# Moving the shared expert's products behind the last routing step, and regrouping the final sum of an adaLN transformer block

## The edit

TensorE's order in the last two batches of routing changes: `prefix` and `earlier_of` of batch 2 come ahead of `spread_inverse(0)`, and those of batch 3, with the counts, ahead of `shared_down(0)` and `spread_inverse(2)`. VectorE's `ungate` waits for both halves of a `spread_inverse`. At the end TensorE sums tiles 0 to 4 and VectorE tiles 5 to 7 (before: the odd tiles and the even ones); ScalarE makes the diagonals of a fifth tile. The last plane's pieces are loaded in the order of batches 3, 2, 0, 1. All gates are on VectorE, by two tiles where both are of one batch, and five stores take the place of eight.

```diff
--- before.py
+++ after.py
@@ -46,8 +46,9 @@
 WIDTHS = (P, P + P // 4, P + P // 2, CAP)
 AHEAD = 2
 WARM, WARM_AGAIN = 4, 2
-SCALED = (0, 2, 4, 6)
-SUMMED = (1, 3, 5, 7)
+SCALED = (5, 6, 7)
+SUMMED = (0, 1, 2, 3, 4)
+LAST_ORDER = (3, 2, 0, 1)
 DIAGS = len(SUMMED) * TOPK
 SPIN = 8
 
@@ -180,7 +181,7 @@
 
 
         diag = [xnT[:, :, :, :].rearrange("p b k t -> p (b k t)")[:, i * TOPK * P:(i + 1) * TOPK * P] for i in range(B)]
-        diag = [d.rearrange("p (k m) -> p k m", k=TOPK) for d in diag]
+        diag = [d.rearrange("p (k m) -> p k m", k=TOPK) for d in diag + [h_tok[:, 0:2, :].rearrange("p n d -> p (n d)")]]
         zeros = xin[:, :, :, :].rearrange("p r h n -> p (r h n)")
 
         beyond = sb("beyond", [P, TILES * TOPK])
@@ -251,7 +252,7 @@
         diag_ready, base_gated = sem("diag_ready"), sem("base_gated")
         plane_loaded = [sem(f"plane_loaded{k}") for k in range(TOPK - 1)]
         last_loaded = [sem(f"last_loaded{b}") for b in range(B)]
-        acc_step, sum_mm, sum_gated, acc_gated = sem("acc_step"), sem("sum_mm"), sem("sum_gated"), sem("acc_gated")
+        acc_step, sum_mm, out_ready = sem("acc_step"), sem("sum_mm"), sem("out_ready")
         stored = sem("stored")
         drop_step, drop_dma, drop_zeroed = sem("drop_step"), sem("drop_dma"), sem("drop_zeroed")
         contrib_reloaded = sem("contrib_reloaded")
@@ -371,7 +372,7 @@
                 if k < TOPK - 1:
                     sp.dma_start(contrib[:, k, :, :], planes[k]).then_inc(plane_loaded[k], 16)
                 else:
-                    for b in range(B):
+                    for b in LAST_ORDER:
                         sp.dma_start(contrib[:, k, NT * b:NT * b + NT, :], contrib_rows[k, b]).then_inc(last_loaded[b], 16)
 
             last_user = E - TOPK
@@ -383,12 +384,10 @@
                 sp.wait_ge(returned[(last_user + k) % XRING], 16 * NH * ((last_user + k) // XRING + 1))
                 load_plane(k)
             out_tiles = out.rearrange("b (n p) d -> (b n) p d", p=P)
-            for b in range(B):
-                sp.wait_ge(sum_gated, b + 1)
-                sp.dma_start(out_tiles[SUMMED[b]], res[:, SUMMED[b], :]).then_inc(stored, 16)
-                sp.wait_ge(acc_gated, b + 1)
-                sp.dma_start(out_tiles[SCALED[b]], res[:, SCALED[b], :]).then_inc(stored, 16)
-            sp.wait_ge(stored, 16 * TILES)
+            for i, (first, n) in enumerate(((6, 2), (5, 1), (4, 1), (0, 2), (2, 2))):
+                sp.wait_ge(out_ready, i + 1)
+                sp.dma_start(out_tiles[first:first + n].rearrange("n p d -> p n d"), res[:, first:first + n, :]).then_inc(stored, 16)
+            sp.wait_ge(stored, 16 * 5)
 
 
 
@@ -626,18 +625,18 @@
             logits_of(2)
             pe.wait_ge(sh_loaded, 48)
             shared_up(0)
-            spread_inverse(0)
             prefix(2)
             earlier_of(2)
+            spread_inverse(0)
             shared_up(1)
             tp_xn(3)
             logits_of(3)
-            spread_inverse(2)
-            shared_down(0)
             prefix(3)
             earlier_of(3)
             pe.wait_ge(earlier_ready, B)
             pe.matmul(counts_out, ones[:, :], earlier[:, B % 2, :], start=True, stop=True).then_inc(counts_mm, 1)
+            shared_down(0)
+            spread_inverse(2)
             shared_down(1)
             shared_up(2)
             shared_up(3)
@@ -739,23 +738,24 @@
 
 
             pe.wait_ge(eo_ready, E)
-            for i, n in enumerate(SUMMED):
-                pe.matmul((b_q, b_k, b_v, b_o)[i][:, 0:D], ident[:, :], res[:, n, :], start=True, stop=False)
+            def total(n):
+                return two((b_q, b_k, b_v)[n // NT])[:, n % NT, :]
+
+            for o, first, n in ((b_q, 0, 2), (b_k, 2, 2), (b_v, 4, 1)):
+                pe.matmul(two(o)[:, 0:n, :], ident[:, :], res[:, first:first + n, :], start=True, stop=False)
             for i in range(SPIN):
                 pe.matmul(b_sim[:, 0:D], ident[:, :], rows[:, 0, 0:D], start=True, stop=True)
 
             pe.wait_ge(diag_ready, DIAGS)
             pe.wait_ge(contrib_ready, 1)
-            for k in range(TOPK):
-                for i, n in enumerate(SUMMED):
-                    if k < TOPK - 1:
-                        pe.wait_ge(plane_loaded[k], 16)
-                    else:
-                        pe.wait_ge(last_loaded[n // NT], 16)
-                    mm = pe.matmul((b_q, b_k, b_v, b_o)[i][:, 0:D], diag[i][:, k, :], contrib[:, k, n, :],
-                                   start=False, stop=(k == TOPK - 1))
-                    if k == TOPK - 1:
-                        mm.then_inc(sum_mm, 1)
+            for k in range(TOPK - 1):
+                pe.wait_ge(plane_loaded[k], 16)
+                for n in SUMMED:
+                    pe.matmul(total(n), diag[n][:, k, :], contrib[:, k, n, :], start=False, stop=False)
+            for n in (4, 0, 1, 2, 3):
+                pe.wait_ge(last_loaded[n // NT], 16)
+                pe.matmul(total(n), diag[n][:, TOPK - 1, :], contrib[:, TOPK - 1, n, :],
+                          start=False, stop=(n != 0 and n != 2)).then_inc(sum_mm, 1)
 
 
         @block.vector
@@ -893,7 +893,7 @@
 
             def ungate(b):
                 js = slice(NT * b, NT * b + NT)
-                dve.wait_ge(inverse_spread, b + 1)
+                dve.wait_ge(inverse_spread, 2 * (b // 2) + 2)
                 dve.wait_ge(centred_done, NT * b + NT)
                 dve.tensor_tensor(res[:, js, :], res[:, js, :], two(b_sim)[:, b % 2, None, :].to_broadcast([P, NT, D]),
                                   ALU.mult).then_inc(base_gated, 1)
@@ -1077,11 +1077,23 @@
             for k in range(TOPK - 1):
                 for i in range(len(SCALED)):
                     add_plane(k, i)
-            for b in range(B):
-                add_plane(TOPK - 1, b)
-                dve.wait_ge(sum_mm, b + 1)
-                dve.tensor_tensor(res[:, SUMMED[b], :], (b_q, b_k, b_v, b_o)[b][:, 0:D], modB[:, b, 3, :],
-                                  ALU.mult).then_inc(sum_gated, 1)
+            def gate(first, n, src):
+                dve.tensor_tensor(res[:, first:first + n, :], src, modB[:, first // NT, 3, None, :].to_broadcast([P, n, D]),
+                                  ALU.mult).then_inc(out_ready, 1)
+
+            add_plane(TOPK - 1, 1)
+            add_plane(TOPK - 1, 2)
+            dve.wait_ge(acc_step, len(SCALED) * (TOPK - 1) + 2)
+            gate(6, 2, res[:, 6:8, :])
+            add_plane(TOPK - 1, 0)
+            dve.wait_ge(acc_step, len(SCALED) * TOPK)
+            gate(5, 1, res[:, 5:6, :])
+            dve.wait_ge(sum_mm, 1)
+            gate(4, 1, two(b_v)[:, 0:1, :])
+            dve.wait_ge(sum_mm, 3)
+            gate(0, 2, two(b_q))
+            dve.wait_ge(sum_mm, 5)
+            gate(2, 2, two(b_k))
 
 
         @block.scalar
@@ -1205,7 +1217,10 @@
             def diagonals(i):
 
                 act_e.wait_ge(wts_ready, 1)
-                act_e.wait_ge(sh_mm, i + 1)
+                if i < B:
+                    act_e.wait_ge(sh_mm, i + 1)
+                else:
+                    act_e.wait_ge(base_ready, 1)
                 for k in range(TOPK):
                     act_e.activation(diag[i][:, k, :], ident[:, :], ACT.Copy,
                                      scale=wts[:, SUMMED[i], k:k + 1]).then_inc(diag_ready, 1)
@@ -1219,7 +1234,7 @@
             shared_silu(2)
             diagonals(0)
             shared_silu(3)
-            for i in range(1, B):
+            for i in range(1, len(SUMMED)):
                 diagonals(i)
 
 
@@ -1390,10 +1405,6 @@
             with pool.Else():
                 fill_dropped()
                 pool.sem_inc(contrib_ready, 1)
-            for b in range(B):
-                pool.wait_ge(acc_step, len(SCALED) * (TOPK - 1) + b + 1)
-                pool.tensor_tensor(res[:, SCALED[b], :], res[:, SCALED[b], :], modB[:, b, 3, :], ALU.mult).then_inc(acc_gated, 1)
-
 
 
 # ---- launch: one core; inputs and outputs as the reference has them ----
```

## What the kernel has to compute

```python
# h: normalised, modulated tokens; gb: gate of the batch
x = _rmsnorm(h, norm_w)
scores = softmax(x @ gate_w.T)
topk_w, topk_ids = top_k(scores, 4); topk_w = topk_w / sum(topk_w)
order = argsort(topk_ids.reshape(-1))
starts = cumsum(counts) - counts
pos = arange(N) - starts[sorted_eid]           # place of a row in its expert's buffer
buf[sorted_eid, pos] = x[tok]                  # dispatch
eo = (silu(buf @ w13_gate) * (buf @ w13_up)) @ w2
routed[tok] += eo[sorted_eid, pos] * topk_w
shared = (silu(x @ shared_gate_w) * (x @ shared_up_w)) @ shared_down_w
out = x_attn + gb * (h + routed + shared)
```

## Baseline

| | |
|---|---|
| median of 3 executions | 188.82 us (188.15 to 188.9) |
| the profiled execution | 187.6 us, span 185.8 us |
| TensorE busy | 151.2 us (81%) |
| VectorE busy | 111.4 us (60%) |
| ScalarE busy | 66.9 us (36%) |
| GpSimd busy | 85.1 us (46%) |
| indirect DMAs that dispatch (L1287) | 32, 1015 ns each |
| granted TensorE clock, mean | 0.95 |

### Profiler output for the unedited kernel

One profiled execution on the slowest core, in us unless ns is written; L12 is line 12 of the kernel. 1 busy time (PEld: TensorE's weight loads), 2 busy tenths in 40 slices (PEclk: granted clock), 3 DMA queues, 4 the chain that ended last, 5 costly groups with the idle time before them and its releaser, 6 DMA issues.

```text
span 185.8 us, 3485 instructions
## 1 busy us (share of the span) xinstructions
PE 151.2 (81%) x898; PEld 125.4 (67%) x898; DVE 111.4 (60%) x370; ACT 66.9 (36%) x151; POOL 85.1 (46%) x104
## 2 busy tenths in 40 slices
PE   7998887888868569982399999999999899696800
PEld 5456776777656457861389989999999789484600
DVE  6246697297998580861115567666687778524740
ACT  4234327235341440791134434454554455000000
POOL 7100000007877787475004757777877765720230
PEclk9999999999999985999569999999999999999995
DMA  5999699999999999952789965755545431299460
GB/s 160 396 376 424 228 381 415 425 385 352 379 374 380 368 309 366 384 183 96 232 221 273 319 215 154 237 154 150 166 151 155 134 126 61 82 366 398 175 227 0
DMA packets 31276, 48.21 MB, mean 259 GB/s; under 512 B 3935, under 2 KB 26245, under 8 KB 29840
## 3 DMA queue, kind: packets, MB, share of 16 engines
q1 hardware_dynamic: 26896, 37.72, 59.9%
q0 software_dynamic: 3792, 8.53, 12.3%
q10 hardware_dynamic: 560, 1.59, 2.3%
HBM read 29.59 MB, written 20.20 MB: 268 GB/s over the span
## 4 chain that ended last, share of the span: by engine, by line
PE 55%; DMA 16%; DVE 8%; issue 7%; ACT 4%; POOL 3%; SPq 1%; POOLq 1%; DVEq 0%; ACTq 0%
PE bank L689 18%; PE bank L700 10%; PE bank L674 6%; DMA contrib<-sb_eo,sb_back_i 5%; DMA sb_modB<-mod_rows 4%; DMA sb_weights<-contrib 3%; POOL slots L1287 2%; PE bank L554 2%; PE bank L547 2%; PE bank L476 2%; DMA mod_rows<-sb_mod 2%; PE bank L517 2%; DMA sb_xin<-slots 1%; DMA slots<-sb_rows,sb_slot_i 1%; PE bank L755 1%
## 5 line engine op out<-in xcount | busy, mean ns | idle before, releaser
L1375 POOL DMA_INDIRECT contrib<-sb_eo,sb_back_i x47 | 45.7, 973 | 31.2 <-DVE sb_back_i L1029 18.8
L1287 POOL DMA_INDIRECT slots<-sb_rows,sb_slot_i x32 | 32.5, 1015 | 49.1 <-issue 46.2
L689 PE MATMUL bank<-sb_xT,sb_weights 128*128 128x128 f32 (+3 forms) x256 | 39.6, 299 | 0.9 <-DVE sb_act L1034 0.5
L689 PEld LDWEIGHTS bank<-sb_xT,sb_weights 128*128 128x128 f32 x256 | 35.1, 195 | 2.2 <-issue 2.0
L1229 ACT ACTIVATE sb_xT<-bank 128x512 f32<-128x512 f32 x32 | 19.1, 597 | 25.4 <-PE bank L674 25.4
L700 PE MATMUL bank<-sb_weights,sb_act 128*128 128x256 f32 x94 | 25.9, 383 | 0.7 <-DVE sb_act L1034 0.6
L1034 DVE TENSOR_TENSOR sb_act<-sb_g_act,bank 128x256 f32<-128x256 f32 x32 | 13.5, 421 | 18.9 <-ACT sb_g_act L1234 18.0
L1039 DVE COPY sb_eo<-bank 128x512 f32<-128x512 f32 x32 | 21.8, 680 | 0.0
L674 PE MATMUL bank<-sb_ident,sb_xin 128*128 128x128 f32 x94 | 16.3, 287 | 6.4 <-DMA sb_xin<-slots 6.4
L674 PEld LDWEIGHTS bank<-sb_ident,sb_xin 128*128 128x128 f32 x94 | 13.0, 149 | 9.7 <-issue 6.8
L1234 ACT ACTIVATE sb_g_act<-bank 128x256 f32<-128x256 f32 x32 | 12.3, 384 | 17.5 <-PE bank L689 16.7
(11 more groups left out here) (151 smaller groups left out, 234.3 us busy)
## 6 DMA issues: line engine op xcount, KB each, us to landing
slots<-sb_xin SPq DMA_DIRECT2D x8, 1056.0 KB, 11.5
sb_weights<-in_L_ffn_w_dram SPq DMA_DIRECT2D x32, 256.0 KB, 5.3
sb_xin<-slots SPq DMA_DIRECT2D x16, 264.0 KB, 3.7
sb_weights<-in_L_ffn_w_dram SPq DMA_DIRECT2D x32, 128.0 KB, 6.0
sb_weights<-contrib SPq DMA_DIRECT2D x3, 1024.0 KB, 5.8
sb_xin<-slots SPq DMA_DIRECT2D x16, 132.0 KB, 2.3
sb_modB<-mod_rows SPq DMA_DIRECT2D x4, 512.0 KB, 13.3
sb_res<-in_L_attn_x_dram SPq DMA_DIRECT2D x4, 256.0 KB, 8.9
```

Of the source, the lines that this page charges most:

```text
L689: mm = pe.matmul(two((b_q, b_k)[u % 2])[:, i, 0:width], w13_sb[:, e, k, i * I:(i + 1) * I], xT[:, u % 2, k, 0:width], start=(k == 0), stop ...
L1287: pool.indirect_dma_start(slots_dram, bass.IndirectOffsetOnAxis(ap=slot_i[:, j, k:k + 1], axis=0), rows[:, j, :], None, bounds_check=E * C ...
L1375: pool.indirect_dma_start(contrib_dram, bass.IndirectOffsetOnAxis(ap=back_i[:, r, h:h + 1], axis=0), eo[:, r, h, :], None, bounds_check=la ...
```

## Forecast, written ahead of the run

The prediction took GpSimd's dispatch to bound the middle, and the last sums, gates and stores the end. Gains of 2.57 and 0.7 us made 3.3 us: 188.82 - 3.3 = 185.5 us, range 184.2 to 187.0 us.

## Timing with the edit

The kernel now needs 4.4% less time.

The kernel after takes 180.15 us (median of 4, 179.87 to 180.8), the one before 188.54 us beside it: a ratio of 0.956, 95% interval 0.9523 to 0.9597. It is 8.4 us faster; 3.3 us were forecast.

What follows compares the result with a forecast made beforehand.

Steps and rivals of the forecast that it cites:

- GpSimd's wait for the last batch's slots goes: Dispatch before the experts: with earlier prefix sums, the 2.88 us wait shrinks to the usual 0.31 gap, gaining 2.57 us.
- The moved products have time until the experts start: TensorE before the experts: the products moved back fit in its idle time of over 6 us there.
- The expert stage keeps the shift: Experts, after dispatch: the stage was expected to keep the 2.57 us gained in the dispatch.
- the last store goes out 0.9 us earlier relative to the planes: Kernel end: regrouped sums and gates issue the last store 0.9 us earlier; double bytes cost 0.2 us, leaving 0.7.
- The sum, 3.3 us: Whole kernel: 2.57 us from the dispatch plus 0.7 us at the end, taking 188.82 to 185.5 us.
- The strongest danger: Experts' first products: TensorE's low clock lasts 4 us longer, giving 189.5 us; slower by over 0.5% had chance 0.03.

Runs made afterwards that it cites:

- the placing alone: Kernel before with the prefix sums of the last two batches moved ahead in TensorE's order, nothing else: 185.37 us, ratio 0.9813.
- the late wait: Kernel after with one more wait, without work, at the end of GpSimd's program until VectorE's last gate is done: 185.43 us, ratio 0.9823.

## Afterwards

### Why the prediction was wrong

The main cause of the 8.4 us is at the end: GpSimd closes its program with a drain of 6.5 to 6.6 us, and the kernel before kept GpSimd busy with gates until 179.05 us of its span, so that this drain, and not the output stores, ended the kernel at 185.8 us, 4.7 us after the stores had landed. With GpSimd's gates moved to VectorE and nothing else changed, the ratio is 0.972, 5.2 us faster. With the whole change, and one wait put at the end of GpSimd's program that does no work, the kernel takes 185.43 us in place of 180.15. The second cause is the earlier prefix sums: alone they give a ratio of 0.981 (0.973 to 0.989), about 3.5 us. The two single gains, 3.5 us (2.0 to 5.0) and 5.2 us (4.1 to 6.3), add up to 8.7, near the 8.3 of the ratio 0.956. Their intervals overlap, so which of the two is the larger is read from the traces: 4.3 us at the drain, behind the stores, and 2.3 us up to the third plane's landing.

Point by point:

- *In the middle, GpSimd's wait for the last batch's slots goes, worth 2.57 us.* Right in mechanism, and in the pair of traces in size too: first to last dispatch issue shrank by 2.58 us (43.64 to 41.06). It is a low figure for the old order: in two other runs with that order GpSimd waited 3.83 and 4.37 us, and putting the old order back into the kernel after cost some 4 us.
- *The moved products have time until the experts start.* Right: the last base was added at 84.4 us, the experts started at 88.65. TensorE was then idle for 4.95 us in place of 6.38.
- *The expert stage keeps the shift.* Right for this pair: from the first transposes to the third plane it takes 81.7 us before and 81.9 after. With the placing alone it took 80.8 us.
- *At the end, the last store goes out 0.9 us earlier relative to the planes, and 0.2 us is lost to its size, so 0.7 us is gained.* Right for the stores: 8.3 us from plane to landing became 7.6. That it fits so well is in part luck: the last store went out 1.1 us earlier and lost 0.4 us, two small misses that cancel.
- *The sum, 3.3 us, is the gain of the kernel.* **This is the step that failed.** The sum stopped at the last store and took its landing for the end. In the profile before, stores issued at 179.21 landed by 181.1, but the span ended at 185.8, and the chain of waits closed not with a store but with GpSimd's queue on the line of the kernel's outermost block. Asking what filled the 4.7 us would have shown the drain, and with it a term of 4.3 us (4.7 before, 0.4 after) that the move of the gates removes. 3.0 us at the stores and 4.3 us behind them are the 7.3 us between the two spans. The medians differ by 1.1 us more than that, as the profiled execution before, 187.6 us, was itself 0.9 us quicker than its median, and the one after, 180.37 us, 0.2 us slower.
- *The strongest danger, a longer stretch at TensorE's low clock when the experts start.* It came in part, and cost little. The first expert's products took 2.49 us in both, and the clock was back at 1.00, 2.4 GHz, from 96 us on in both; but the experts started 2.5 us earlier in the kernel after, so counted from their first transposes the low clock lasted some 6.0 us there and 4.6 us before (windows of half a microsecond). The whole stage was 0.2 us longer, against the 4 us that this danger was priced at.

The range, 184.2 to 187.0 us, holds the time of the kernel with the placing alone (185.0 to 185.4 us); it had no room for the drain.

### What to carry to other kernels

Follow the chain of waits to the end of the span, not to the last store, and look at the closing instructions of each engine; where the end lies some us behind the last landing, ask which engine finished its program last. An engine with a long closing drain should finish early: in this kernel four gates of 0.72 us on GpSimd cost 4.3 us at the end, though VectorE did the same gates in 0.42 us each. The Trainium skill's page "GPSIMD Engine Reference" (section "Engine selection") advises VectorE for elementwise work, as GpSimd takes about twice as long with two inputs; the trace agrees nearly (0.72 beside 0.42 us, 1.7 times), but the larger price here was where the work stood. And a step on which a queued engine waits should stand in the program's order directly behind what it needs; work with time to spare goes behind it.

### What the runs showed of the hardware

GpSimd's closing drain took 7,313 ns in the two kernels where its last gate started with it, of which some 6.5 us remained behind the gate; 6,528 ns behind a mere wait; and 6,607, 6,608 and 6,608 ns where GpSimd's last work was an indirect DMA. TensorE's took 1,205 to 2,027 ns, VectorE's 672 to 1,989 ns and ScalarE's 412 to 414 ns, but these three ended within about 0.1 us of the end of their engine's last work in all six traces. Only GpSimd's went on for microseconds behind it. SyncE's took 13 ns.

What the drain does in that time is open. Open too is why it begins at 164.9 us in the kernel after, when the last indirect DMA was issued by 161.3: no busy record of GpSimd stands between. It is not the landing of these rows that it waits for in the end: the last plane's loads, which wait for them, began at 166.37 us, 5.1 us before the drain was over, and in the kernel with the late wait they began 9.3 us before the drain did.

The dispatch at GpSimd's own pace is steady, 41.06, 40.97 and 41.05 us from first to last issue in the three runs with the new order. With the old order it was 43.64, 44.77 and 45.09 us, and the granted clock fits: TensorE's products stood ahead of the prefix sums, and the earlier its clock fell to 1.2 GHz in that stretch, the longer GpSimd waited. From 66 to 68 us the clock was 1.00 in the kernel before, 0.81 in the run with GpSimd's gates moved, and 0.50 in the run with the old order put back; the waits were 2.88, 3.83 and 4.37 us. In the run with the placing alone the clock was at 0.50 from 70 to 78 us, and GpSimd waited no longer than its usual 0.30 us. That the clock sets the spread was read from these traces and not tried by itself.

The stage of the experts goes with the clock in the same way. Counted from the experts' first transposes, the clock stayed at 0.50 for some 3.6, 3.8, 4.6, 5.2, 6.0 and 6.5 us in the six traces (the placing alone, the late wait, before, GpSimd's gates moved, after, the old order put back), and the stage to the third plane took 80.8, 81.1, 81.7, 81.7, 81.9 and 82.2 us in the same order: over the whole spread, 1.4 us of stage for 2.9 us of low clock. This too was read and not tried.
